# A second wait ahead of each batch of gathers in a graph layer

**Trace summary.** How to read it: one execution, slowest core, us unless ns; L and a number is a source line. 1 busy time by engine, 2 the same in 40 slices (tenths; PEclk the granted TensorE clock), 3 DMA queues, 4 the chain that set the end, 5 groups by cost and what they waited for, 6 DMA issues and landing times.

```text
span 5435.8 us, 43194 instructions
## 1 busy us (share of the span) xinstructions
PE 1970.2 (36%) x10963; PEld 1800.8 (33%) x10963; DVE 2904.7 (53%) x4875; ACT 1228.6 (23%) x2163; POOL 3067.0 (56%) x3229
## 2 busy tenths in 40 slices
PE   3445333333333333333333333333333333333333
PEld 3444333233333333333333333333333233333333
DVE  2223566455555555555555555555555555555555
ACT  2222222122222222222222222222222222222221
POOL 4334555555565655556555655655555565556554
PEclk8667665666666665666666665665666665666656
DMA  4433444444444444444444444444444444444443
GB/s 147 112 110 113 130 132 128 123 127 125 133 131 127 133 131 134 125 138 127 126 138 135 133 123 131 133 137 127 121 130 132 132 133 132 129 134 143 120 135 90
DMA packets 320392, 698.18 MB, mean 128 GB/s; under 512 B 126510, under 2 KB 202496, under 8 KB 305397
## 3 DMA queue, kind: packets, MB, share of 16 engines
q0 software_dynamic: 151344, 408.89, 26.4%
q1 hardware_dynamic: 151920, 262.96, 14.7%
q10 hardware_dynamic: 16879, 23.55, 1.5%
HBM read 663.32 MB, written 31.81 MB: 128 GB/s over the span
## 4 chain that ended last, share of the span: by engine, by line
DVE 42%; another core or an unknown queue 36%; issue 10%; PE 6%; ACTq 2%; DVEq 2%; ACT 1%; SPq 1%; DMA 0%; POOL 0%; POOLq 0%
DVE scaled_x L691 8%; DVE diff L670 8%; DVE logit L678 7%; DVE ps_z L661 7%; DVE hot_en L683 5%; PE ps_sum L544 3%; PE ps_z L527 2%; ACTq L375 2%; DVE square L648 1%; DVEq L660 1%; DVE rstd L650 1%; DVE y L727 1%; DVE mix L725 1%; DVE stats L730 1%
## 5 line engine op out<-in xcount | busy, mean ns | idle before, releaser
L511 POOL DMA_INDIRECT arena<-table,src_at x3013 | 2864.8, 951 | 2023.2 <-DVE scaled_x L691 1083.9
L544 PE MATMUL ps_sum<-scaled_x,hot_en 128*128 128x130 f32 x6446 | 1363.7, 394 | 2265.0 <-DVE scaled_x L691 1635.2
L544 PEld LDWEIGHTS ps_sum<-scaled_x,hot_en 128*128 128x128 f32 x6446 | 1272.9, 300 | 2331.6 <-issue 2330.7
L661 DVE TENSOR_TENSOR ps_z<-ps_z,arena 128x896 f32<-128x896 f32 x431 | 477.0, 1107 | 1593.9 <-remote 1451.7
L601 ACT ACTIVATE ps_log<-logit,b_col 128x7 f32<-128x7 f32 x461 | 124.1, 269 | 3752.0 <-DVE logit L678 2990.3
L691 DVE TENSOR_TENSOR scaled_x<-arena,ps_log 128x896 f32<-128x896 f32 x461 | 495.9, 1076 | 171.3 <-ACT ps_log L601 171.3
L670 DVE SCALAR_TENSOR_TENSOR diff<-ps_z,w_rows 128x896 f32<-128x896 f32 x461 | 502.5, 1090 | 105.9 <-PE ps_z L527 64.4
L522 PE MATMUL ps_z<-parts,hot_ne 126*128 126x128 bf16 x3223 | 412.9, 274 | 283.4 <-ACT hot_ne L594 142.3
L678 DVE TENSOR_REDUCE logit<-diff 128x7 f32<-128x896 f32 x461 | 497.6, 1079 | 24.7 <-issue 0.5
L586 ACT ACTIVATE away<-dst_rows,neg_ids 126x896 bf16<-126x896 int32 x461 | 474.3, 1029 | 111.1 <-issue 105.5
L683 DVE TENSOR_TENSOR hot_en<-ps_win,rel 128x896 f32<-128x896 f32 x461 | 497.2, 1079 | 0.0
(11 more groups left out here) (76 smaller groups left out, 855.1 us busy)
## 6 DMA issues: line engine op xcount, KB each, us to landing
dst_rows<-in_dst SPq DMA_DIRECT2D x115, 1764.0 KB
arena<-table,src_at POOLq DMA_INDIRECT x3013
parts<-parts_of SPq DMA_DIRECT2D x461, 31.5 KB
table<-group_rows ACTq DMA_DIRECT2D x25, 500.0 KB
parts_of<-stage SPq DMA_DIRECT2D x116, 96.0 KB
winT<-in_x_cols SPq DMA_DIRECT2D x116, 64.0 KB
window<-in_x SPq DMA_DIRECT2D x116, 64.0 KB
out<-yout SPq DMA_DIRECT2D x116, 64.0 KB
```

The lines of the kernel that those rows point to most:

```text
L511: nc.gpsimd.indirect_dma_start(gath[:, slot_of(g) + t, :], None, table, ids)\
L544: last = nc.tensor.matmul(ps_sum[:, 0:SW], hot_en[:, b, t, :], scaled_x[:, b, t, :], start=(g == 0 and t == 0), stop=(stop and t == tiles_ ...
L661: v.tensor_tensor(ps_z[b][:, 0:n, :], ps_z[b][:, 0:n, :], gath[:, lo:lo + n, 0:F], ALU.subtract).then_inc(z_read, 1)
```

**Timings so far.**

- median of three runs: 5424.3 us (5411.01 to 5450.79)
- the profiled execution: its time, its span: 5437.55 us, 5435.8 us
- POOL busy: 3067.0 us, 56%
- DVE busy: 2904.7 us, 53%
- PE busy (matmul, weight load): 1970.2 us, 36%; 1800.8 us, 33%
- ACT busy: 1228.6 us, 23%
- gathers from the table: 3013, the first issued at 511.7 us and the last at 5397.6 us
- chain that ended last: DVE 42%, another core or an unknown queue 36%, issue 10%, PE 6%

**Task.**

```python
theta = x[dst] - x[src]
w = sigmoid(relu(theta @ W1 + b1) @ W2 + b2)
agg = segment_sum(w * theta, dst, num_segments=n_nodes)
indeg = segment_sum(ones((n_edges, 1)), dst, num_segments=n_nodes)
out = layernorm(x + agg + indeg * (x @ W4 + b4))
```

**Modification.** Ahead of the gathers of batch g, from g = 32 on (counted from 0), POOL now also waits until `z_ready` has reached g, which is until TensorE has ended the own side of batch g-1. Nothing else is altered.

```diff
                 if g >= RB:
                     pool.wait_ge(scaled, g - RB + 1)
                     pool.sem_inc(pool_gate, 1)
+                if g >= HEAD + 2:
+                    pool.wait_ge(z_ready, g)
+                    pool.sem_inc(pool_gate, 1)
                 for t in range(tiles_of(g)):
```

**Outcome.** New time over old: 0.9109, so faster.

With the added wait the kernel takes 4951.73 us (median of 10 runs, 4941.01 to 4961.25) against 5438.81 us before (10 runs, 5411.01 to 5461.88): a ratio of 0.9109, 95% interval 0.9087 to 0.913. It is 487 us faster; 5930 us had been forecast.

What follows compares the result with a forecast made beforehand. The prediction saw no engine busy throughout, but a cycle of DVE stalls and POOL pauses; 108 chunks paying 4.2 to 5 us more each gave 5900 to 5960 us. It forecast 5930 us, range 5200 to 6500 us.

Steps and rivals of the forecast that it cites:

- POOL issues seven gathers in 8.8 us: Gather stage: a gather every 1.25 us, against 11.3 us a batch; the missing 2.5 us, some 10 us a chunk, are pauses.
- after a stall it starts later: POOL's restart after a pause: sum and own side follow the scaling, ending at 3111.4 against 3107.2, 4.2 us more.
- The sum built on this step: Whole kernel: 108 chunks pay 4.2 to 5 us each, giving 5900 to 5960 us, called the likelier case.
- If the stall stays once a chunk: DVE's stall of some 13 us stays at one a chunk; the other case, whenever the arena is used up, gives 6400 us.
- POOL runs three batches ahead instead of four: POOL's lead over scaling: the own side of batch g-1 needs batch g-3 scaled, where the old wait asked for g-4.
- The strongest way to the other side: POOL's long gather runs cause the stall; shorter runs end it, about 4900 us; faster by over 1% had chance 0.25.

**Why the prediction was wrong.**

The main cause: in the kernel before, TensorE's signal that an own side is done (that a batch's destination projections are in place) is held while POOL's gathers run. Of the 188 late signals (over 1.5 us) from 900 to 4600 us, 135 came 2.5 to 5 us after the end of POOL's last gather, 29 sooner in a pause, and 24 while POOL was issuing. DVE stood still for 13 us about once in four batches, until POOL had used up the arena and stopped; and POOL could go on only when the late signal had come and DVE had scaled a batch: 199 pauses, 5.4 us each on average. With the change POOL stops on that signal itself, earlier, and goes on as soon as it comes: 193 pauses of 3.4 us. The idle time ahead of the gathers fell by 473.6 us, and the kernel by 487 us. That the gathers hold the signals is shown by a kernel with plain loads in their place: no signal was late (0 of 341). That a pause in the gathers helps by itself is shown by a kernel that has no such wait and lets POOL fill a spare tile for 3.53 us ahead of every second batch: one run, 5260.41 us, under every run of the kernel before (5411 and more), with 9.4 us of waits for scaled rows left of 1083.9; of 83 own sides that ended in a pause there, 80 were signalled within 0.3 us, and the late signals that are left (139 of 314) are 3.9 us late at the median, against 13.1 before. With fills of 0.97 us the time stayed that of before (ratio 1.0017).

Point by point:

- That POOL issues seven gathers in 8.8 us, and that what a batch takes beyond this are pauses, some 10 us in each chunk of four batches, was right, and it holds after: the 4.4 us a chunk that were won (four times 11.34 - 10.23) are pauses.
- **The step that failed: "after a stall it starts later".** The prediction let the new wait begin where the old one ends, when DVE has scaled a batch, and added TensorE's sum and own side, 4.2 us, behind the scaling. In the trace after, the own side that POOL waits for has already run while POOL was still gathering (matmuls at 3038.98, POOL's last gather at 3040.79); only its signal is outstanding, and POOL goes on 0.8 us behind it. The pause is shorter by 2 us on average (3.4 against 5.4), not longer by 4.2. (The sum built on this step is also a little off: 5424 + 108 x 4.2 gives 5878 us, where the prediction has 5900.)
- Behind it stood a second mistake, that DVE's stall is given ("If the stall stays once a chunk"). It was priced as a constant of the kernel, with its cause left at "remote", the trace's word for an end that it can put down to no engine. The trace of before would have told it: the own side of the stalled batch is on record 23 us ahead of DVE's start, and its rows had landed.
- That POOL runs three batches ahead instead of four stood as part of the reason for a later start. With that alone, the old wait tightened by a batch, the kernel took 0.9969 of the time of before: no cost, and a gain of 0.3%.
- The strongest way to the other side, that POOL's long runs of gathers hold back TensorE and DVE and that shorter runs win back half of each chunk's 10 us, about 4900 us, is close to what happened: 4952 us. Two parts of it were not so: shorter runs alone do not do it (with breaks of 0.97 us after every 14 gathers nothing was won), and the half had no row behind it, so that its number came so near (4.4 us of 10) is luck. It got too small a chance (0.25 for a gain of over 1%), though three facts in the trace of the kernel before spoke for it: the stall ended 4.6 us behind POOL's last gather, POOL was gathering through most of it, and the trace had nothing to name as its end.

With plain loads the transfers ran at 194 GB/s and no signal was late. The Trainium skill, SBUF — State Buffer, section "SBUF: two separate sides", has the engines' ports and those of the transfers apart, so that neither slows the other; the kernel with plain loads agrees. The Trainium skill, TensorE: Matmul & The Clock Gate, section "The cost: per-tile semaphore tail", counts some 26 ns for each signal behind small matmuls packed side by side. The signals of the kernel with plain loads are of that order, at most 0.02 us behind the modelled end; in the kernel before the median of the late ones was 13 us, and there the measurement decides.

What stays open is how the gathers hold the signals. The runs do not tell whether it is POOL's issuing, the indirect rows or their queue, since the plain loads changed all three; nor does the trace tell whether the matmuls' results were late as well or only the signals.

**What to carry to other kernels.**

A stall whose end the trace cannot name should be traced to the record of the semaphore (the counter that is waited for) before a change is priced: if the producer's work is long done and the signal is late, ask which engine has to stop for it to come. Where POOL gathers in long runs and TensorE feeds the next engine, a place at which POOL waits for TensorE's latest signal can cost a few microseconds and win more (here 3.4 us a pause, in place of 5.4); the wait that hurts is the one that needs a late signal and then a chain of work behind it. An added wait is priced by when its own condition is raised, not by adding it behind the wait that is already there.

**What the runs showed of the hardware that was not expected.**

- TensorE goes on for a while under held signals: behind the own side at 3078.34, ten matmuls of the next sum started at their usual pace, and then one every 1.4 to 2.8 us until 3100.8.
- When the signals came, four came together: two sums' and two own sides' between 3101.59 and 3102.14 us, 0.55 us for work whose matmuls were spread over 26 us.
- Fills of 0.97 us between the gathers won nothing, fills of 3.53 us did, both ahead of every 14 gathers. POOL's gathers themselves were not slow: the last packet of a batch ended 1.5 us (median) after POOL's last gather of it, before and after the change.
